# Moving side work, statistics and row-maximum transfers to other steps of an attention layer's schedule

### What is the reference?

```python
B, T, D, H, TE = 8, 512, 256, 16, 512        # shapes as run
xn = layer_norm(x, norm_w, norm_b)
q = (xn @ q_w + q_b).reshape(B, T, H, -1)
k = (xn @ k_w + k_b).reshape(B, T, H, -1)
att = einsum('bnhl,bmhl->bnmh', q, k) + (1 - mask) * -1e6
att = softmax(att, axis=2)
v = ((xn @ v_w + v_b) * mask).reshape(B, T, H, -1)
y = einsum('bnmh,bmhl->bnhl', att, v).reshape(B, T, D)
scale, shift = split(silu(cond) @ emb_w + emb_b)
h = layer_norm(y, sb_norm_w, sb_norm_b) * (1 + scale) + shift
out = x + silu(h) @ out_w + out_b
```

### What does the change do?

Five things move, and nothing is computed anew. The side transposes of y and of the normed y get other steps. VectorE's cast of the second part (LATE "proj") goes to the head of its step, and its second place in the step now lies ahead of the first reduction. The statistics of x and y are taken at other places. GpSimd takes the rest of group 0 before the root and its second part before the scaling of y. SyncE places the maxima behind the saves of the parts and the mask rows for three of the four groups.

```diff
--- before.py
+++ after.py
@@ -80,18 +80,18 @@
 FIRST_JOBS = {1: ("xturn", 0, 1, AZ), 2: ("xturn", 1, 1, AZ), 3: ("proj", 0, 1, AZ), 5: ("vproj", 0, 1, AZ),
               6: ("proj", 1, 1, AZ), 7: ("vproj", 1, 1, AZ), 8: ("proj", 2, 1, AZ)}
 
-SIDE = {1: ("yturn", 3, -1), 5: ("yturn", 0, 0), 7: ("hturn", 0, -1), 9: ("yturn", 1, 0),
-        11: ("hturn", 1, -1), 13: ("yturn", 2, 0)}
+SIDE = {1: ("yturn", 3, -1), 6: ("yturn", 0, 0), 7: ("hturn", 0, -1), 9: ("hturn", 1, -1),
+        11: ("yturn", 1, 0), 14: ("yturn", 2, 0)}
 
 TURNS = {2: 1, 6: 2, 10: 3, 14: 4}
 
 TURN_OF = {3: 2, 0: 6, 1: 10, 2: 14}
 
-LATE = {(1, 2): ("proj", 3, 0), (6, 1): ("proj", 0, 1), (8, 2): ("hturn", 0, -1), (10, 1): ("proj", 1, 1),
-        (12, 2): ("hturn", 1, -1), (14, 1): ("proj", 2, 1)}
+LATE = {(1, 2): ("proj", 3, 0), (6, 0): ("proj", 0, 1), (8, 2): ("hturn", 0, -1), (10, 0): ("proj", 1, 1),
+        (11, 0): ("hturn", 1, -1), (14, 0): ("proj", 2, 1)}
 LATE_FIRST = {(8, 0): ("proj", 1, 1), (14, 1): ("proj", 2, 1)}
-X_STAT = {(11, 0): (0,), (11, 2): (1,), (12, 0): (2,), (13, 0): (3,), (14, 2): (4,)}
-Y_STAT = {(2, 2): (0,), (3, 0): (1,), (3, 2): (2,), (4, 0): (3, 4)}
+X_STAT = {(11, 2): (0,), (12, 2): (1,), (13, 0): (2,), (13, 2): (3,), (14, 2): (4,)}
+Y_STAT = {(3, 0): (0,), (3, 2): (1,), (4, 0): (2,), (4, 2): (3,), (5, 0): (4,)}
 X_STAT_FIRST = 5
 
 TURN_STEP = 8
@@ -993,8 +993,8 @@
                     late_job(b, t, 0)
                     stats_at(b, t, 0)
                     split_max(b, t)
+                    late_job(b, t, 1)
                     max_pair(b, t, 0)
-                    late_job(b, t, 1)
                     stats_at(b, t, 1)
                     max_pair(b, t, 1)
                     late_job(b, t, 2)
@@ -1124,17 +1124,19 @@
                     pool.tensor_copy(mask_now[:, :], mask_col[:, :, bass.ds(b + 1, 1)].rearrange("p c b -> p (c b)")
                                      ).then_inc(now_ready, 1)
 
+                if not (isinstance(b, int) and b == -1):
+                    take_rest(b, 0, 1)
+                if exists(b - 1) and not last_body(b):
+                    wait(pool, turned["hturn"], KD * (b - 1))
+                    root(y_vareps, y_rstd, y_stat_ready, y_rstd_ready, b - 1)
+                if not (isinstance(b, int) and b == -1):
+                    take_part2(b, 0, 1)
                 if exists(b - 1):
                     if last_body(b):
                         last_norms()
                     else:
-                        wait(pool, turned["hturn"], KD * (b - 1))
-                        root(y_vareps, y_rstd, y_stat_ready, y_rstd_ready, b - 1)
                         scale(y, y_norm, y_negmean, y_rstd, y_rstd_ready, y_norm_ready, b - 1, CH)
-                if not (isinstance(b, int) and b == -1):
-                    take_rest(b, 0, 1)
-                    take_part2(b, 0, 1)
-                if exists(b - 1):
+
                     wait(pool, h_lin_ready, KD * (b - 1))
                     if isinstance(b, int) and b == 1:
                         pool.wait_ge(setup_done, 1)
@@ -1196,7 +1198,7 @@
             sp.wait_ge(maskp_ready, 1)
             sp.dma_start(mask_dram[:, :, :], mask_parts[:, :, :]).then_inc(mask_saved, 16)
 
-            def spread(b, i, db):
+            def spread(b, i, db, turns_first):
 
                 d, n = b + db, NG * (b + db) + i
                 def save(copy, part, ready):
@@ -1208,7 +1210,8 @@
                 if exists(d):
                     save(0, 0, part0_ready)
                     save(1, 0, part0_ready)
-                place_max(b, i)
+                if turns_first:
+                    place_max(b, i)
                 if exists(d):
                     save(2, 1, part1_ready)
                     save(3, 2, part2_ready)
@@ -1223,6 +1226,8 @@
                         sp.dma_start(k_rows[HALF * half:HALF * half + PARTS, i, PAIRS * half:PAIRS * (half + 1), :],
                                      mask_dram[bass.ds(d, 1)].rearrange("a s t -> (a s) t").unsqueeze(1).broadcast_to(
                                          (PARTS, PAIRS, T))).then_inc(rows_filled[i], 16)
+                if not turns_first:
+                    place_max(b, i)
                 if exists(d):
                     sp.wait_ge(copies_saved, 16 * COPIES * (n + 1))
                     for half in range(1 if first and i < 2 else 2):
@@ -1242,14 +1247,14 @@
 
                     wait_apart(sp, maskp_ready, out_ready, 2 * (b - 1))
                     sp.dma_start(x_res[:, :, :], batch_of(x_dram, b - 1)).then_inc(res_loaded, 16)
-                spread(b, 3, 0)
-                spread(b, 0, 1)
+                spread(b, 3, 0, True)
+                spread(b, 0, 1, False)
                 if exists(b + 2) and not (isinstance(b, int) and b == -1):
 
                     wait_apart(sp, maskp_ready, x_norm_ready, CH * (b + 2))
                     load_x(b + 2)
-                spread(b, 1, 1)
-                spread(b, 2, 1)
+                spread(b, 1, 1, False)
+                spread(b, 2, 1, isinstance(b, int) and b == -1)
                 for i in range(2):
                     if exists(b - 1):
                         wait_apart(sp, maskp_ready, out_ready, 2 * (b - 1) + i + 1)
```

### Where does the old version spend its time?

How to read it: one execution, slowest core, us unless ns; L and a number is a source line. 1 busy time by engine, 2 the same in 40 slices (tenths; PEclk the granted TensorE clock), 3 DMA queues, 4 the chain that set the end, 5 groups by cost and what they waited for, 6 DMA issues and landing times.

```text
span 543.9 us, 10029 instructions
## 1 busy us (share of the span) xinstructions
PE 515.5 (95%) x2840; PEld 190.5 (35%) x2843; DVE 415.1 (76%) x661; ACT 368.1 (68%) x674; POOL 193.6 (36%) x240
## 2 busy tenths in 40 slices
PE   8698999899999999999999999999999999988896
PEld 3343333233333333333333333333333333312243
DVE  6577778887887878787887878787887877797335
ACT  2204777677776787577776787677777778666751
POOL 4534213435324333434334333434334333142003
PEclk9988999999999999999999999999999999999999
DMA  5632324242435343252434343342434333350011
GB/s 134 222 116 89 93 90 127 87 137 79 131 90 165 99 123 96 68 166 87 128 93 160 98 127 94 90 152 79 123 97 156 97 99 88 93 156 17 1 56 62
DMA packets 55050, 57.95 MB, mean 107 GB/s; under 512 B 12376, under 2 KB 42200, under 8 KB 55024
## 3 DMA queue, kind: packets, MB, share of 16 engines
q1 hardware_dynamic: 54480, 56.84, 35.3%
q10 hardware_dynamic: 544, 0.79, 0.4%
HBM read 36.35 MB, written 21.00 MB: 105 GB/s over the span
## 4 chain that ended last, share of the span: by engine, by line
PE 74%; ACT 9%; issue 6%; DVE 5%; DMA 2%; SPq 2%; ACTq 1%; DVEq 0%; POOL 0%; POOLq 0%
PE pv_ps L511 20%; PE st_ps L492 18%; PE mx_ps L466 11%; PE job_ps L549 8%; ACT probs L644 7%; PE job_ps L556 5%; PE job_ps L569 4%; PE mx_ps L594 3%; DVE negmax L820 2%; ACT h_tanh L692 2%; PE mx_ps L476 2%; PE st_ps L410 1%; PE mx_ps L599 1%; DMA qk_dram<-qk_parts 1%; SPq L1184 1%
## 5 line engine op out<-in xcount | busy, mean ns | idle before, releaser
L820 DVE TENSOR_REDUCE negmax<-mx_ps 128x2 f32<-128x1024 f32 x256 | 303.5, 1221 | 91.4 <-PE mx_ps L466 91.3
L644 ACT ACTIVATE probs<-st_ps 128x512 f32<-128x512 f32 x512 | 278.8, 600 | 116.0 <-PE st_ps L492 114.2
L492 PE MATMUL st_ps<-q_rows,k_rows 115*128 115x512 bf16 x512 | 161.8, 384 | 8.5 <-ACT probs L644 5.4
L511 PE MATMUL pv_ps<-probs,v_rows 128*32 128x512 f32 x1024 | 136.4, 605 | 0.0
L1077 POOL TENSOR_TENSOR qk_rest<-qk_full,qk_parts 128x512 f32<-128x512 f32 x31 | 36.0, 1160 | 142.6 <-ACT qk_parts L656 142.1
L466 PE MATMUL mx_ps<-k_rows,q_rows 51*128 51x512 bf16 x512 | 79.7, 385 | 6.1 <-DMA k_rows<-qk_dram 4.3
L492 PEld LDWEIGHTS st_ps<-q_rows,k_rows 115*128 115x128 bf16 x512 | 39.5, 97 | 118.5 <-ACT probs L644 85.2
L1086 POOL TENSOR_TENSOR qk_parts<-qk_rest,qk_parts 128x512 bf16<-128x512 f32 x31 | 36.0, 1163 | 102.1 <-DVE qk_parts L894 100.3
L549 PE MATMUL job_ps<-x_norm_t,w_qk 128*128 128x512 f32 x116 | 59.5, 605 | 0.0
L466 PEld LDWEIGHTS mx_ps<-k_rows,q_rows 51*128 51x128 bf16 x512 | 15.7, 94 | 112.1 <-issue 51.7
L511 PEld LDWEIGHTS pv_ps<-probs,v_rows 128*32 128x32 f32 x1024 | 20.1, 108 | 31.4 <-issue 27.6
(11 more groups left out here) (112 smaller groups left out, 394.1 us busy)
## 6 DMA issues: line engine op xcount, KB each, us to landing
qk_dram<-qk_parts SPq DMA_DIRECT2D x128, 128.0 KB
q_rows<-qk_dram SPq DMA_DIRECT2D x124, 96.0 KB
k_rows<-qk_dram SPq DMA_DIRECT2D x124, 96.0 KB
x_in<-in_x SPq DMA_DIRECT2D x16, 256.0 KB, 2.9
x_res<-in_x SPq DMA_DIRECT2D x8, 512.0 KB, 4.0
out<-out_sb SPq DMA_DIRECT2D x16, 256.0 KB, 2.6
w_e<-in_L_cond_emb_w SPq DMA_DIRECT2D x1, 1024.0 KB, 5.7
k_rows<-mask_dram SPq DMA_DIRECT2D x64, 6.0 KB
```

The costliest lines, as they stand in the source:

```text
L492: pe.matmul(st_ps[u % ST_BANKS][:, :], k_rows[0:ROWS_ALL, g, h, c * P:(c + 1) * P], q_rows[0:ROWS_ALL, g, h, :], start=True, stop=True).th ...
L511: mm = pe.matmul(pv_ps[VW * h:VW * (h + 1), :], v_rows[:, c, g * GH + h, :], probs[:, t % P_SLOTS, h, :], start=(c == 0), stop=(c == CH - ...
L644: act.activation(probs[:, t % P_SLOTS, h, :], st_ps[u % ST_BANKS][:, :], ACT.Exp).then_inc(exp_done, 1)
L820: dve.tensor_reduce(by_pair[:, :, j, c], mx_ps[j][:, :, :], AXIS_X, ALU.max, negate=True).then_inc(max_done, 1)
```

### How long did it take before?

| | before |
|---|---|
| median of runs | 545.67 us |
| time of the profiled execution | 545.67 us |
| span of its profile | 543.9 us |
| TensorE busy | 515.5 us (95%) |
| VectorE busy | 415.1 us (76%) |
| ScalarE busy | 368.1 us (68%) |
| GpSimd busy | 193.6 us (36%) |

### What happened to the run time?

Slower: a run takes 0.83% more time than it did.

The changed kernel takes 550.21 us (median of 4 runs, 549.0 to 550.89) where the one before takes 545.32 us (4 runs, 544.8 to 545.82). The ratio is 1.0083 with a 95% interval of 1.0061 to 1.0105. The profiled execution of the changed kernel took 549.22 us, its span is 547.5 us, 3.6 us over that of before.

A forecast was written before the change was run, and what follows sets the result against it. The prediction took TensorE's instruction order to bound the kernel where the change acts. It summed minus 1.5 us (ScalarE's relief) and plus 0.8 us (VectorE's reading of y) to 544.9 us, range 543.0 to 546.8.

The forecast's parts named there:

- no matmul is added or removed: Whole kernel: the change adds or removes no arithmetic, matmul or transfer.
- The relief of ScalarE: Step 12: with the tanh in step 10, a 0.23 to 0.28 us stretch goes, 1.4 to 1.7 us over six batches.
- about 0.1 us for VectorE's reading of y: Step 12: y's reading follows a reduction and x statistics, so the next mx_ps matmuls may wait some 0.1 us.
- VectorE's pile-up at step 15: Step 15: y is read behind reductions and moments, costing 0.3 to 0.6 us; on the slower side, holding TensorE 0.5 us.
- the wait of the last output job: Before the last output job: a 0.20 us wait and slack, whose place step 15's cost takes.
- a loss of 0.1 to 0.2: Per batch: the net loss in us through VectorE's reading of y, set against the gain at step 12.
- The maxima placed late: Row maxima go out about 2 us later but land 0.8 us before use; slower side: hold TensorE 0.5 us per batch.
- the slower side: Every batch: VectorE's pile-up at step 15 and the late maxima hold TensorE 0.5 us each, giving 548 us; chance slower 0.21.

### Why was the prediction wrong?

The prediction was 544.9 us, 0.8 us under the 545.67 us known then; measured were 550.21 us against 545.32, 4.9 us slower.

**The main cause: two side transposes left the steps in which they cost nothing.** A side transpose is four 128x128 transposes on TensorE that turn the finished y of one group of heads; a step's length is counted here from TensorE's values product in it to the next one. Every fourth step (2, 6, 10, 14) TensorE transposes the row maxima and must wait for VectorE's last reduction of the step before. The step ahead of it therefore lasts 4.07 us whether the last 0.4 us of TensorE's time in it are filled or not: in both kernels the transpose of the maxima starts 0.06 us after that reduction ends. Before the change the transposes of y stood there; the change takes those of group 0 from step 5 to 6 and those of group 2 from 13 to 14. Steps 5 and 13 stay at 4.07 us, with a new wait of 0.38 and 0.32 us, while step 6 grows from 3.43 to 3.81 us and step 14 from 3.42 to 3.80. Over all batches that is 3.19 us at step 6 and 2.77 at steps 13 and 14. With these two moves alone the kernel before took 557.49 us, against 545.0 without them, so the moves cause a loss: of its 11.1 us by steps, 4.2 stand at steps 6 and 7, 2.8 at steps 13 and 14, and 4.2 at step 15, where TensorE waits for VectorE to read y. The changed kernel with them put back, and with them the y statistics and the order of GpSimd's work, took 545.64 us, 1.0005 times the kernel before (0.9986 to 1.0024). And the kernel before with three of every four of these transposes of groups 0, 1 and 2 left out took 544.67 us, 0.9984 times as long (0.9967 to 1.0002), with no step of the middle batch shorter: there they were free.

**The step that failed.** The prediction set down that no matmul is added or removed, and gave the two moved transposes no cost on TensorE; for their move it priced only when VectorE reads y. That holds where the time of a matmul counts the same in every step, and here it does not: the term that it put at nothing measured 0.38 us per batch at step 6. TensorE was busy 63.43 of 64 us and the matmul of the maxima's transpose showed no wait, since 0.43 us of useful work just covered it. The sign stood in the row beside it: its weight load waited 0.45 us for VectorE's reduction in step 6, and the 32 such loads of the whole kernel waited 15.2 us in total. By the Trainium skill, page "Perfetto Trace Analysis", section "Identifying the Most-Contended Engine", the matmul busy share is not a good measure of how close a kernel is to roofline, because pipelined matmuls look smaller in the trace. The runs here bear out the caution, though for another reason: in a kernel that shows TensorE 95% busy, 72 transposes could go without a gain, as another engine's wait took their place.

**The relief of ScalarE came as forecast, and was a little larger.** Moving the transpose of the normed y from step 11 to 9 was to take ScalarE's tanh out of step 12 and save 0.23 to 0.28 us per batch, less about 0.1 us for VectorE's reading of y. Step 12 went from 3.78 to 3.55 us, 0.23 less, although its score tiles for six steps ahead start 0.13 us later (1.13 us after its values product, 1.00 elsewhere); summed over the batches step 12 gains 1.97 us. That the tanh is the cause is read from the rows, where it now runs in step 10 and the pair of score tiles that took 0.88 us takes 0.65; no run moved it alone.

**VectorE's pile-up at step 15 was seen, but part of its bill was missed.** Reading y behind the moments (the last part of the statistics of x) was to cost 0.3 to 0.6 us and to replace the wait of the last output job. The new wait is 0.28 us and step 15 even gets 0.12 us shorter. But the prediction took no account of step 14, where the reading had stood in the gap before the reductions: steps 14 and 15 together went from 8.12 to 8.38 us. With the moments of x moved behind the reductions of step 15 the changed kernel took 547.71 us, 2.5 us less, and step 15 fell from 4.58 to 4.23 us; with the transpose of group 2 put back to step 13 alone it took 548.68 us, and step 15 fell to 4.23 us as well. Each takes about 0.3 us per batch off the two steps; they were not run together. With three of four transposes left out the changed kernel took 547.2 us; steps 14 and 15 stayed at 8.39 us together (8.38 with them), so it is VectorE and not the transposes' time that binds there. At step 6 it is mostly TensorE: that step fell from 3.81 to 3.48 us, of which step 7 took 0.11 back.

**The sum.** Per middle batch the prediction had a gain of about 0.25 us less a loss of 0.1 to 0.2. Its own terms (0.1 us at step 12, 0.3 to 0.6 at step 15, less a wait of 0.20) give a loss of 0.2 to 0.5; the rest was a slack that no row shows. From 545.67 us its sum comes to 545.0 and not 544.9. Measured are 0.42 us more per middle batch (61.05 to 61.47): 0.38 more at step 6, 0.23 less at step 12 and 0.26 more at steps 14 and 15.

**The maxima placed late were harmless,** as the main line of the prediction had it: no matmul's wait names them. For the slower side it named 0.5 us for VectorE at step 15 and 0.5 us for these maxima. The second cost nothing; the first was a real cost, but of 0.26 us over steps 14 and 15, and the larger one, at step 6, was not named.

**What the other parts are worth.** The two moves alone made the kernel 12.5 us slower, the whole change 4.9: the earlier casts, the other places of the statistics, the swap of the transposes at steps 9 and 11 and the two reorderings save 7.3 us of what the moves cost (557.49 less 550.21). Without the moves, and with GpSimd's order and the y statistics of before, they come to nothing (545.64 against 545.0 us): at steps 6 and 14 they add 0.12 and 0.46 us per batch, and at 12 and 15 they give back 0.23 and 0.47. Which of them does what was not tried one by one. Step 6 was not separated by a run of its own either. The nearest is the difference between the two runs above with group 2's transpose put back, alone and together with group 0's, the y statistics and GpSimd's order: 3.0 us (548.68 against 545.64), 2.1 by steps, with 2.3 at step 6.

### What carries over to other kernels?

Before moving work that looks the same wherever it stands, look at what the very next instruction waits for, in the rows of the weight loads too, and at when that work ends on the other engine: work just ahead of such a wait can be free, and a busy share of 99% does not say it isn't. A cheap test is to leave the work out; if nothing gets faster, it stands in a free place and should stay. When a reader of a shared bank moves too, sum the whole queue of its engine ahead of it, in the step it leaves as well as in the one it enters.

### What was not expected of the hardware?

The start of the kernel, ahead of its first step, varied from 0.8 us less to 1.1 us more than in the kernel before between the profiled runs; with the very same instructions there (the kernel before with transposes left out) it took 0.93 us more. The granted clock over the first 49 us was 0.90 before and 0.93 in the changed kernel. The steps of the middle batches repeat within 0.02 us from batch to batch, and where nothing was changed also from kernel to kernel, so 0.1 us in a step could be read where the whole time scatters by 1 us or more.
